# Cross-attention and a block-scaled FFN on eight cores: 46 constant matmuls and a new order on every engine

## The chip, the cores and the metric

The kernel runs on all eight cores of one Trainium2 chip. Each core takes 8 of the 64 batches and works alone; nothing is exchanged between cores. The metric is device time in microseconds (us) of the slowest core. A profiled execution also gives a span, from the first to the last instruction of a core. The engines are named TensorE (PE; its weight loads are PEld), VectorE (DVE), ScalarE (ACT), GpSimd (POOL) and SyncE (SP).

## The reference, cut to what matters

Per batch, x and ctx are matrices of 64 channels by 256 positions.

```python
q, k, v = proj(Wq, layernorm(x)), proj(Wk, ctx), proj(Wv, ctx)   # 8 heads of 8 channels
q, k    = rope(q), rope(k)                                        # rotates 4 of the 8
p       = softmax(q k^T / sqrt(8))                                # 256 x 256 per head
x       = x + proj(Wo, p v)
y       = q_act(layernorm(x))              # 32-wide blocks, shared power of two, few bits
inter   = silu(y @ q_w(w_gate)^T) * (y @ q_w(w_up)^T)             # 1024 wide
x       = x + q_act(inter) @ q_w(w_down)^T
```

`q_w` quantises the weights in the same block format, and the kernel does that on the chip as well.

## The kernel before, in words

A core's 8 batches form 4 pairs; two batches of 64 channels fill the 128 partitions. Each pair goes through the stages below, and stages of different pairs overlap.

**Projection and parts.** `normalise_x` (POOL) makes the layer norm, `project_qk` (PE, L581) makes q, k and their rotated partners with fp32 matmuls of 256 columns, in two halves; `evacuate_qk` (ACT) copies them out. For pair 0 the rotation and the cut into three bf16 parts is done by DVE (`first_rotation`, L1014), later by POOL. The parts are spread by DMA into `q_stack` and `k_stack`: for pair 0 tile by tile from two queues (`load_first_tiles`, L426; SP takes tiles 0 and 2, ACT's queue tiles 1 and 3), for later pairs through scratch memory.

**Scores, twice.** `scores(n)` (PE, L538) multiplies the parts for head pair n into the two banks S_BANK; `head_max(n)` (DVE, L862) reduces them to the negative row maximum. There are 64 of each, and `scores(n)` waits for the maximum n-2. After 8 maxima `cut_max` (DVE, four small steps, `cut_max(4n)` to `(4n+3)`) cuts them in parts, `turn_max` (PE) transposes them, `evacuate_max` (ACT) copies them, and `load_max_rows` (SP) puts them as rows into `q_stack`. `scores_t(n)` (PE, L553) then makes the transposed scores less the maximum into the two banks T_BANK, and `exp(n)` (ACT, L716) the probabilities. `pv` (PE, L565) multiplies by v.

**Output and FFN of a pair.** `evacuate_o` (ACT), `turn_out` (PE), `invert_sums` and `divide` (DVE), `turn_back` (PE), `evacuate_back` (ACT), `project_out` (PE), `residual` (DVE), the second layer norm (DVE and POOL), the quantisation of x (`x_amax` to `x_quantise`, DVE), `turn_xq`, `gate_up` (PE, L642, bf16, 512 columns), `gate` (ACT), `silu`, `inner` and the `inter_` steps (DVE) with `inner_scale` and `inner_quantise` (POOL; DVE for the last two halves, numbers 6 and 7), `turn_iq` (PE), `evacuate_iq` (ACT), `down` (PE, L662), `finish` (DVE, L1007) and the store. Most of PE's small outputs share the bank M2, and `take` (L531) makes the next user of a bank wait until the last one has been copied out.

**Weights.** They come in 6 chunks; the `w_` steps run on DVE, ACT and POOL beside the attention, and `turn_weights` transposes them on PE.

**Order.** The order of every engine is written out by hand: the table `AT` (L72) gives every stage instance a step, each engine runs through the steps from 0 to `STEPS`, and within a step through its stages in a fixed sequence. Engines wait for one another by semaphores alone, so a step is a place in an engine's queue and no time. An instruction that waits holds up all that stand behind it on its engine.

## Time and profile before

| | |
|---|---|
| Time, median of 3 runs | 140.51 us (140.01 to 141.4) |
| Profiled execution, its own time | 140.0 us |
| Span of its slowest core (core 4) | 137.3 us |
| Spans of the eight cores | 135.9 to 137.3 us |
| Busy, share of the span | DVE 83%, PE 73%, ACT 60%, POOL 59%, PE weight loads 37% |
| Mean granted TensorE clock | 0.864 to 0.885 |

The profiled execution takes 2.7 us more than the span of its slowest core; that is time before the first and after the last instruction. A granted clock of 1.00 is TensorE's higher level (2.4 GHz), 0.50 the lower one (1.2 GHz).

### The profile page before, as it was taken

What the parts mean: (1) busy time and instruction counts of PE and PEld (TensorE: products, weight loads), DVE (VectorE), ACT (ScalarE), POOL (GpSimd) and SP (SyncE); (2) the same over time, 40 slices, a digit from 0 to 9 for tenths busy, and PEclk for the clock granted to TensorE, in tenths of its full rate; (3) what the DMA queues carried; (4) which work ended last, traced back from release to release, by engine and by line L of the source; (5) the groups of instructions that cost most, each with busy time, mean ns of one, the idle gap of its engine ahead of it and who ended that gap; (6) DMA issues with size and microseconds to landing.
All of it is one profiled execution on the core that took longest, in us unless ns stands there. A gap on an engine that the chain in (4) does not pass through costs nothing.

```text
span 137.3 us, 2261 instructions; the slowest of 8 cores (135.9 to 137.3 us)
## 1 busy us (share of the span) xinstructions
PE 100.6 (73%) x700; PEld 51.2 (37%) x704; DVE 114.4 (83%) x265; ACT 81.9 (60%) x154; POOL 81.7 (59%) x73
## 2 busy tenths in 40 slices
PE   0081780954797789899999999798999848457652
PEld 0070660621162233346543565332443523213330
DVE  5609987399899999999999999998889487999911
ACT  4022640843249978888998998769799624124130
POOL 7504168898969948967919791482478357074000
PEclk9999555599559999999999999999999999985555
DMA  4899965327435833039131200000000010010011
GB/s 113 149 296 331 322 221 96 65 30 148 110 77 163 172 75 106 0 94 230 41 108 33 85 5 0 4 5 2 4 2 0 5 38 0 0 38 0 0 41 38
DMA packets 12931, 11.15 MB, mean 81 GB/s; under 512 B 1387, under 2 KB 11243, under 8 KB 12919
## 3 DMA queue, kind: packets, MB, share of 16 engines
q1 hardware_dynamic: 12023, 10.62, 29.1%
q10 hardware_dynamic: 896, 0.39, 1.7%
q8 instruction: 5, 0.08, 0.3%
q14 instruction: 7, 0.06, 0.1%
HBM read 7.21 MB, written 2.88 MB: 74 GB/s over the span
## 4 chain that ended last, share of the span: by engine, by line
PE 40%; DVE 29%; DMA 10%; ACT 8%; issue 7%; SPq 3%; POOL 1%; DVEq 0%; POOLq 0%
DVE nm L865 11%; PE ps L574 10%; PE ps L562 8%; PE ps L548 8%; DMA x_in<-in_x 6%; DMA k_stack<-parts_sb 4%; PE ps L619 3%; ACT probs L720 3%; PE ps L650 2%; PE ps L633 2%; DVE w_raw L399 2%; DVE w_am L1045 2%; PE ps L668 1%; ACT iq_t L756 1%; PE ps L590 1%
## 5 line engine op out<-in xcount | busy, mean ns | idle before, releaser
L865 DVE TENSOR_REDUCE nm<-ps 128x2 f32<-128x512 f32 x64 | 41.5, 682 | 4.4 <-PE ps L548 4.0
L720 ACT ACTIVATE probs<-ps 128x512 f32<-128x512 f32 x64 | 36.2, 602 | 5.3 <-PE ps L562 3.7
L548 PE MATMUL ps<-k_stack,q_stack 96*128 96x256 bf16 x128 | 25.0, 293 | 9.5 <-DVE nm L865 5.2
L562 PE MATMUL ps<-q_stack,k_stack 99*128 99x512 bf16 x64 | 22.5, 387 | 0.8 <-ACT probs L720 0.5
L574 PE MATMUL ps<-probs,v_sb 128*32 128x256 f32 x256 | 19.2, 389 | 0.0
L548 PEld LDWEIGHTS ps<-k_stack,q_stack 96*128 96x128 bf16 x128 | 10.1, 101 | 23.2 <-DVE nm L865 9.6
L1203 POOL TENSOR_TENSOR w_r<-w_raw,w_anchor 128x1024 bf16<-128x1024 f32 x6 | 12.8, 2130 | 10.0 <-DVE w_raw L399 10.0
L590 PE MATMUL ps<-xn,w_attn_sb 128*128 128x256 f32 x16 | 8.1, 601 | 11.0 <-POOL xn L1149 11.0
L1194 POOL TENSOR_TENSOR w_raw<-w_raw,w_inv 128x1024 f32<-128x1024 f32 x6 | 12.6, 2096 | 2.1 <-DVE w_inv L1055 2.0
L405 POOL TENSOR_TENSOR y<-inter,inv 128x512 f32<-128x512 f32 x6 | 6.5, 1082 | 12.0 <-DVE inv L997 12.0
L1208 POOL TENSOR_TENSOR w_q<-w_r,w_pow 128x1024 bf16<-128x1024 bf16 x6 | 11.6, 1928 | 1.4 <-DVE w_r L1066 1.4
L1045 DVE TENSOR_REDUCE w_am<-w_raw 128x32 f32<-128x1024 f32 x6 | 7.1, 1210 | 4.1 <-DMA w_raw<-in_w_gate 4.1
L783 ACT CAST parts_sb<-qk 128x768 bf16<-128x768 f32 (+1 forms) x8 | 5.8, 775 | 7.3 <-issue 4.6
L562 PEld LDWEIGHTS ps<-q_stack,k_stack 99*128 99x128 bf16 x64 | 5.8, 98 | 10.5 <-ACT probs L720 5.0
L766 ACT ACTIVATE qk_raw<-ps,tables_sb 128x256 f32<-128x256 f32 x8 | 3.4, 471 | 10.0 <-PE ps L590 10.0
L590 PEld LDWEIGHTS ps<-xn,w_attn_sb 128*128 128x128 f32 x16 | 4.4, 312 | 12.3 <-issue 7.5
L756 ACT COPY iq_t<-ps 128x512 bf16<-128x512 bf16 x8 | 4.7, 588 | 6.7 <-PE ps L659 6.7
L574 PEld LDWEIGHTS ps<-probs,v_sb 128*32 128x32 f32 x256 | 5.6, 108 | 7.9 <-issue 5.7
L411 POOL TENSOR_TENSOR iq<-r,pow 128x512 bf16<-128x512 fp8e4 x6 | 6.5, 1082 | 2.4 <-DVE r L1004 2.4
L399 DVE TENSOR_TENSOR w_raw<-w_raw,w_anchor 128x1024 f32<-128x1024 f32 x6 | 7.2, 1208 | 0.0
L590 PE MATMUL ps<-c_in,w_attn_sb 128*128 128x256 f32 x16 | 7.2, 545 | 0.0
L797 ACT ACTIVATE tanh_sb<-ps 128x512 f32<-128x512 f32 x8 | 4.8, 605 | 3.8 <-PE ps L650 3.8
(96 smaller groups left out, 201.5 us busy)
## 6 DMA issues: line engine op xcount, KB each, us to landing
parts_scratch<-parts_sb SPq DMA_DIRECT2D x12, 192.0 KB, 3.6
q_stack<-parts_scratch SPq DMA_DIRECT2D x12, 96.0 KB
k_stack<-parts_scratch SPq DMA_DIRECT2D x6, 192.0 KB
w_raw<-in_w_gate SPq DMA_DIRECT2D x2, 512.0 KB, 7.4
w_raw<-in_w_up SPq DMA_DIRECT2D x2, 512.0 KB, 9.0
w_raw<-in_w_down SPq DMA_DIRECT2D x2, 512.0 KB, 9.4
x_in<-in_x SPq DMA_DIRECT2D x4, 128.0 KB, 8.4
c_in<-in_ctx SPq DMA_DIRECT2D x4, 128.0 KB, 8.2
```

The lines of the kernel that those rows point to most:

```text
L399: ops.tensor_tensor(y, y, w_anchor[:, c % 2, :], ALU.add).then_inc(done, 1)
L405: ops.tensor_tensor(blocks(y2[:, n, :]), blocks(inter[:, n, :]), spread(inv2[:, n, :], 16), ALU.mult).then_inc(done, 1)
L548: mm = nc.tensor.matmul(ps[:, S_BANK + hh, qt * T:(qt + 1) * T], q_stack[0:STACK_ROWS, slot, hh, tile, qt * P:(qt + 1) * P], k_stack[0:STA ...
L562: nc.tensor.matmul(ps[:, T_BANK + kt, :], k_stack[0:SHIFT_ROWS, slot, tile, kt * P:(kt + 1) * P], q_stack[0:SHIFT_ROWS, slot, :, tile, :], ...
L574: mm = nc.tensor.matmul(ps[32 * j:32 * j + 32, O_BANK, g * T:(g + 1) * T], v_sb[:, p % 2, kt, 8 * b + 4 * g + j, :], probs[:, quad % 2, j ...
L590: nc.tensor.matmul(ps[:, M0 + i // 2, (i % 2) * T:(i % 2 + 1) * T], w_qk[:, i, :], src, start=True, stop=True).then_inc(s_qkp, 1)
L720: nc.scalar.activation(probs[:, (n // 4) % 2, (n // 2) % 2, n % 2, :], ps[:, T_BANK + n % 2, :], ACT.Exp, scale=HD ** -0.5).then_inc(s_exp, 1)
L865: nc.vector.tensor_reduce(nm[:, b, NM.index("maximum"), at:at + NQ], ps[:, S_BANK + n % 2, :].rearrange("p (q k) -> p q k", q=NQ), AX.X, A ...
L1045: nc.vector.tensor_reduce(chunk(w_am, c, SCALES), blocks(chunk(w_raw, c)), AX.X, ALU.max, apply_absolute_value=True).then_inc(s_wam, 1)
L1194: nc.gpsimd.tensor_tensor(blocks(chunk(w_raw, c)), blocks(chunk(w_raw, c)), spread(chunk(w_inv, c, SCALES), SCALES), ALU.mult).then_inc(s_ ...
L1203: nc.gpsimd.tensor_tensor(w_r[:, c % 2, :], chunk(w_raw, c), w_anchor[:, c % 2, :], ALU.subtract).then_inc(s_wr, 1)
L1208: nc.gpsimd.tensor_tensor(blocks(chunk(w_q, c)), blocks(w_r[:, c % 2, :]), spread(chunk(w_pow, c, SCALES), SCALES), ALU.mult).then_inc(s_w ...
```

## The change

A function `keep_busy` is added on PE. It multiplies the identity (`ident`) by 512 columns of ones into the first bank of T_BANK; nobody reads the result. The table gets a row `busy` with 46 entries. The first 30 come ahead of the first use of that bank by `scores_t`; the first of them waits for the two constants. The 31st waits for the last `exp`. No other call waits for anything, and none signals anything. The 46 calls stand in PE's queue as follows: 5 ahead of `project_qk(0)`, 6 between the two `project_v` of the first two pairs and `scores(0)`, 5 between `scores(0)` and `scores(1)`, 1 behind `scores(3)`, 2 behind the first half of pair 2's `project_qk`, 5 behind `scores(8)`, 3 behind `scores(9)`, 2 behind `scores(14)`, 1 behind `scores(15)`; then 3 behind `down(0)`, 2 and 3 on either side of the second `gate_up` of pair 3, 1 behind its last `gate_up`, 3 and 4 on either side of `turn_iq(5)`.

Every other row of the table gets new steps too (SP's commands keep their sequence). The places at which the sequence differs and of which the text below speaks:

- PE: `scores(0)`, `scores(1)`, first half of pair 2's `project_qk`, `scores(2)`, `scores(3)`, second half, `scores(4)` becomes `scores(0)`, 5 busy, `scores(1)` to `scores(3)`, 1 busy, first half, 2 busy, `scores(4)` to `scores(8)`, 5 busy, second half. At the end `gate_up(7)`, `pv` 28, 29, `turn_iq(1)`, `pv` 30, 31 becomes `pv` 28, 29, the last `scores_t`, `turn_weights(4)`, `gate_up(7)`, `pv` 30, `turn_iq(1)`, `pv` 31.
- DVE: `w_power(0)` and `w_inverse(0)` leave the `first_rotation` steps and stand behind them. `ln1_stats(3)` and `ln1_moments(3)` go from ahead of the first maximum to behind the second, `ln1_scales(3)` behind the eighth; `w_round(0)` goes from behind the third maximum to behind the eighth. `x_scaled(2)` and `inter_inverse(3)` go from behind `invert(3)` to ahead of it. `finish(1)` and `x_quantise(3)` go ahead of `silu(5)`. `finish(2)` goes from behind `inner_quantise(6)` to ahead of it.
- ACT: the second `evacuate_max` goes from behind the seventh `exp` to behind the first. The copies of pair 2's `project_qk` go behind the DMA commands of `load_first_tiles` for batch 1.

```diff
 AT = {
...
+    "busy": (
+        0, 1, 2, 3, 4, 24, 25, 26, 27, 28, 29, 31, 32, 34, 35, 36, 40, 42, 43, 49, 50, 51, 52, 53, 58, 59, 60, 67, 68,
+        70, 281, 282, 283, 306, 307, 309, 310, 311, 314, 316, 317, 318, 320, 321, 322, 324,
+    ),
...
-    "project_qk": (3, 4, 13, 15, 31, 34, 53, 58),
+    "project_qk": (6, 7, 15, 18, 41, 54, 73, 74),
...
-    "turn_iq": (246, 254, 272, 275, 297, 298, 309, 310),
-    "down": (262, 278, 304, 311),
+    "turn_iq": (261, 270, 290, 292, 315, 319, 329, 330),
+    "down": (279, 294, 325, 331),
...
-    "inter_round": (238, 241, 269, 270, 292, 296, 306, 309),
-    "inner_quantise": (242, 250, 270, 271, 294, 297, 307, 310),
-    "finish": (266, 286, 308, 311),
+    "inter_round": (253, 266, 285, 286, 312, 313, 326, 329),
+    "inner_quantise": (256, 267, 286, 288, 313, 315, 328, 330),
+    "finish": (282, 301, 327, 331),
...
-STEPS = 312
+STEPS = 332
+EARLY_BUSY = 30
...
+            def keep_busy(i):
+
+                if i == 0:
+                    pe.wait_ge(s_ident, 4)
+                    pe.wait_ge(s_one, 1)
+                elif i == EARLY_BUSY:
+                    pe.wait_ge(s_exp, 8 * BATCHES)
+                nc.tensor.matmul(ps[:, T_BANK, :], ident[:, :], ones[:, 0:2 * T], start=True, stop=True)
+
             for step in range(STEPS):
+                for i in due(step, "busy"):
+                    keep_busy(i)
                 for n in due(step, "scores_t"):
                     scores_t(n)
```

## Rows read from the trace of the kernel before

**Rows 1.** The page, part 2: busy tenths in 40 equal slices, clock below.

```profile
DVE  5609987399899999999999999998889487999911
...
PEclk9999555599559999999999999999999999985555
```

**Rows 2.** Windows of core 4: length, busy by engine (x instructions), clock, DMA.

```profile
80.00:100.00 20.00, 18.74 (x168) 8.42 (x169) 18.92 (x53) 16.43 (x33) 9.70 (x9) 1.00 0.01 2
...
24.00:27.00 3.00, 2.69 (x9) 1.96 (x10) 1.29 (x2) 2.52 (x3) 2.41 (x3) 0.50 0.46 76
...
123.50:137.30 13.80, 7.40 (x36) 3.85 (x34) 7.76 (x18) 2.94 (x5) 1.81 (x2) 0.50 0.06 20
```

**Rows 3.** The chain that ended last, in order of time: start, length, what.

```profile
18.21 6.05 DMA k_stack<-parts_sb
24.30 1.03 PE ps L548 x4
25.34 1.71 PE ps L590 x4
...
131.45 0.60 PE ps L659 x4
...
132.80 1.88 PE ps L668 x8
134.70 0.42 DVE out_sb L1011
```

**Rows 4.** Timeline around the first scores: start, length, instruction, idle before.

```profile
18.88 0.43 DVE L851 BATCH_NORM_STATS2 bn<-x_in 128x6 f32<-128x256 f32 x1
...
19.64 1.19 PE L599 MATMUL ps<-w_attn_sb,c_in 128*128 128x128 f32 x4 [0.55 <-ACT v_sb L745]
...
20.28 0.30 DVE L855 BATCH_NORM_AGGREGATE mv<-bn 128x2 f32<-128x6 f32 x2
...
24.30 1.03 PE L548 MATMUL ps<-k_stack,q_stack 96*128 96x256 bf16 x4 [3.47 <-DMA k_stack<-parts_sb]
...
24.95 1.29 DVE L865 TENSOR_REDUCE nm<-ps 128x2 f32<-128x512 f32 x2 [1.78 <-PE ps L548]
...
27.48 0.69 DVE L865 TENSOR_REDUCE nm<-ps 128x2 f32<-128x512 f32 x1 [1.25 <-PE ps L548]
...
37.26 1.29 DVE L865 TENSOR_REDUCE nm<-ps 128x2 f32<-128x512 f32 x2 [0.36 <-PE ps L548]
```

**Rows 5.** Core 7's timeline, its first scores.

```profile
23.57 1.03 PE L548 MATMUL ps<-k_stack,q_stack 96*128 96x256 bf16 x4 [5.11 <-DMA k_stack<-parts_sb]
```

**Rows 6.** Timeline of core 4: the same operations at the two clocks.

```profile
116.85 0.60 PE L650 MATMUL ps<-up_t,xq_t 128*128 128x512 bf16 x2
...
123.11 1.04 PE L650 MATMUL ps<-gate_t,xq_t 128*128 128x512 bf16 x2 [0.98 <-DVE hg L974]
...
117.29 1.04 PE L668 MATMUL ps<-down_t,iq_t 128*128 128x256 bf16 x8
...
114.70 0.38 PE L659 MATMUL ps<-ident,iq 128*128 128x128 bf16 x4 [0.24 <-POOL iq L411]
```

**Rows 7.** Timeline where pair 3 leaves the attention.

```profile
107.01 1.07 PE L574 MATMUL ps<-probs,v_sb 128*32 128x256 f32 x16
...
107.11 0.59 ACT L756 COPY iq_t<-ps 128x512 bf16<-128x512 bf16 x1 [0.56 <-PE ps L659]
...
108.15 0.59 ACT L726 COPY o_sb<-ps 128x512 f32<-128x512 f32 x1 [0.45 <-PE ps L574]
...
109.91 0.36 DVE L909 RECIPROCAL inv_sums<-ps 128x32 f32<-128x32 f32 x1 [2.07 <-PE ps L619]
...
110.53 0.42 DVE L916 TENSOR_TENSOR o_q<-ps,inv_sums 128x256 f32<-128x256 f32 x1
```

**Rows 8.** Timeline of the tail.

```profile
129.53 0.42 DVE L1011 SCALAR_TENSOR_TENSOR out_sb<-ps,x 128x256 f32<-128x256 f32 x1
...
130.32 0.69 DVE L411 TENSOR_TENSOR iq<-r,pow 128x512 bf16<-128x512 fp8e4 x1
```

More of the change, by code:

```diff
@@ L118 @@
-    "evacuate_weights": (108, 123, 180, 189, 252, 261),
[3 rows of a table added]
+    ),
+    "evacuate_qk": (7, 8, 18, 21, 57, 58, 83, 85),
+    "first_tiles": (23, 46),
+    "high": (14, 37, 66, 96),
+    "middle": (16, 45, 72, 116),
+    "evacuate_v": (22, 59, 149, 193),
+    "evacuate_max": (65, 80, 105, 135, 163, 186, 220, 241),
+    "evacuate_o": (99, 134, 164, 182, 215, 238, 256, 272),
+    "evacuate_back": (157, 205, 255, 284),
+    "evacuate_xq": (222, 246, 286, 303),
+    "gate": (225, 232, 252, 262, 289, 298, 307, 312),
@@ L119 @@
+    "evacuate_iq": (264, 271, 290, 293, 317, 321, 330, 331),
+    "evacuate_weights": (126, 144, 199, 212, 268, 276),
     "max": (
[3 rows of a table removed]
[3 rows of a table added]
     ),
     "cut_max": (
[L125 to L132 removed]
@@ L167 @@
-    "ln1_rstd": (2, 10, 29, 36),
-    "ln2_rstd": (171, 207, 252, 275),
-}
-STEPS = 312
+        53, 54, 55, 59, 72, 73, 77, 78, 95, 98, 99, 102, 118, 119, 129, 130, 146, 149, 158, 160, 170, 171, 176, 177,
+        201, 203, 210, 217, 229, 230, 235, 237,
+    ),
+    "ln1_stats": (3, 9, 23, 38),
+    "ln1_moments": (4, 10, 24, 39),
+    "ln1_scales": (5, 12, 31, 50),
+    "invert": (148, 191, 244, 280),
+    "divide": (150, 200, 246, 281),
+    "residual": (172, 218, 258, 288),
+    "ln2_stats": (178, 223, 260, 289),
```

108 lines of the change are left out of this document (45 added, 63 removed), and 24 rows, old and new, of the table AT.

## The prediction

> **What bounds the kernel now.** I read the page's slices first. DVE is at eight tenths or more from slice 9 to slice 31, and TensorE's granted clock is at its lower level in three places: slices 5 to 8, 11 to 12 and the last four [rows 1]. The windows then say what the lower clock can cost. In the dense middle the clock is at 1.00 anyway, and DVE works 18.92 of 20 us with PE at 18.74 and ACT at 16.43 [rows 2]: DVE bounds the middle, the clock has nothing to give there, and a new order can win only what DVE stands idle, about 1 us in 20. From 24 to 27 DVE works 1.29 of 3 us, and from 123.5 on 7.76 of 13.8, both at 0.50 [rows 2]. So the money lies at two ends, and the chain agrees: at the front it goes over the landing of the first tile, four matmuls of scores and four of pair 2's projection; at the back over the last `turn_iq`, `evacuate_iq`, `down(3)` at 1.88 and `finish(3)` [rows 3]. The timeline shows the front stall: DVE waits 1.25 us for PE before its third maximum, because half a projection stands between the scores [rows 3, 4].
>
> The profiled execution took 140.0 us; the median of the three runs is 0.5 above it. The sum is made against 140.0.
>
> **The price of one constant matmul.** The trace of before has none. The nearest rows are `gate_up`'s two 512-column bf16 matmuls: 0.60 at 1.00 and 1.04 at 0.50 [rows 6]. What does not scale cancels in the difference of 0.44, which is two matmuls' worth of half their low price: 0.22 each at the high clock, 0.44 at the low one. All 46 are 10 us of PE at high and 20 at low, so where they stand decides. Since they wait for nothing, one that stands ahead of work already due delays it by its full price.
>
> **First 11.** Five run on the constants before the first projection, when PE has nothing to do until the layer norm is there: cost nothing. Six (1.3 or 2.6 us) stand behind `project_v(1)`, ahead of `scores(0)`. PE waits there 3.47 us for the first tile's DMA, 5.11 on core 7 [rows 4, 5], which covers them on these cores. Taking two DVE steps out of the rotation could start that DMA some 0.25 us earlier; but the landing comes 6.05 us after the last command's start [rows 3], most of it transfer beside other traffic, so I count 0 and keep 0 to -0.25 for the range.
>
> **Between the first scores.** Taking the projection away from in front of `scores(2)` gives back the stall of 1.25. In return five constants now stand between `scores(0)` and `scores(1)`: 1.1 or 2.2 us, plus the two matmuls of `scores(1)` (0.25 or 0.5, from four in 1.03 at low [rows 4]). DVE has one maximum, 0.65 (two in 1.29), to fill it: a new stall of 0.7 at high, 2.05 at low. Besides, `ln1_stats(3)`, `ln1_moments(3)` and `ln1_scales(3)` (0.43, 0.15, about 0.1) ran inside the 1.78 us in which DVE waited for the first scores [rows 4]; behind the first maxima they cost their 0.7. Sum: -1.25 + 0.7 + 0.7 = +0.15 at high, +1.5 at low. At low the projection half (1.71 [rows 3]) and three constants (1.3) ahead of `scores(4)` outlast the two maxima before it, for up to 0.7 more. Which clock? Before, it was still low from 24 to 27 [rows 2] after PE had stood. The six constants shorten this stand to 3.47 - 2.6 = 0.9 us on core 4, but leave 2.5 on core 7, and the slowest core makes the time. I take **+0.9**, between the ends, because the rows show both kinds of core; range +0.15 to +2.2.
>
> **To the end of the early constants.** The other 11 early ones stand behind `scores(8)`, `scores(9)`, `scores(14)` and `scores(15)`, where PE has been waiting for maxima; at high they fit (five are 1.1 us, two maxima 1.3). They keep the clock up for the second projection half and `turn_max`, and the stall of 0.36 at 37.26 [rows 4] goes: **-0.3**. ACT's `exp(1)` now waits behind the second `evacuate_max`, which hangs on all 16 maxima and eight cuts. ACT then starts its row of exponentials some 2 us late, with 3.6 us to spare per 20 in the middle [rows 2]: **0**, range ±0.5. The same ±0.5 covers the rest of the new middle.
>
> **Leaving the attention.** `pv` 28 and 29 no longer stand behind `exp(63)`. Of the 16 matmuls of `pv` that took 1.07 ahead of the last `evacuate_o` [rows 7] only half is left behind `turn_iq(1)`; `evacuate_o(7)` can start when `evacuate_iq(1)` ends (107.11 + 0.59) instead of at 108.15: -0.45. Two DVE steps move from between `invert(3)` and `divide(3)` into the 2.07 us in which DVE waits there; `divide` follows `invert` after 0.3 instead of 0.62 [rows 7]: -0.3. Three constants behind `down(0)` are 0.66 in a gap of about 0.6: +0.1 (+0.7 at low). Together **-0.65**. From there DVE is nearly full to the end of `inner_quantise(7)` at 131.01, so this arrives there whole.
>
> **The tail.** `finish(2)` ahead of `inner_quantise(6)` lets `turn_iq(6)` start at once, so that its copy is out of M2 when `inner_quantise(7)` ends (130.32 + 0.69); before, `turn_iq(7)` started 0.44 later, at 131.45 [rows 3, 8]: **-0.35**. If 16 late constants keep the clock at 1.00 to the end, `down(3)` takes 1.04 instead of 1.88 and the last `turn_iq` 0.38 instead of 0.60 [rows 3, 6]: **-1.05**. What is queued behind `finish(2)`: both last quantisations. `down(2)` has to be done by `inter_round(6)`'s end, about 128; at high it is. At low the four constants ahead of it (1.8) and its own 1.86 end near 129.8, and DVE waits 1.5. Range of the tail -1.4 to +1.2.
>
> The four transposes of `turn_iq` are shorter at the high clock, 0.38 against 0.60 [rows 3, 6], so I count them. The Trainium skill, "TensorE: Matmul & The Clock Gate", Part 4 (PE-mode transpose), says of transposes that the full rate does not engage for them; by it the tail would keep 0.2 of this, and the row decides against it.
>
> **Sum.** +0.9 - 0.3 - 0.65 - 0.35 - 1.05 = -1.45, so 138.55 by the profiled execution. As runs of before lie up to 1.4 above it and the median 0.5, I add 0.35 and predict **138.9 us**. Bounds: all best 140.0 - 0.25 + 0.15 - 0.36 - 0.5 - 0.75 - 1.4, near 137; all worst 140.5 + 2.2 + 0.5 + 1.2 with nothing won, 144.4.
>
> **Rivals.**
> 1. *The clock is already high at the first scores* on every core. For it: 0.9 us of stand on core 4 is little. Against: 2.5 on core 7. The front then costs 0.15: 138.1.
> 2. *The clock pays little, the order nothing.* What is won on the chain by the clock is 1.05 at the tail and 0.3 early; +0.9 at the front takes most of it back, and the moves before `turn_out(3)` gain nothing if ACT's late start is handed on to `exp(63)`. That gives 140.5 - 0.45 = 140.05. For it: the middle is full on all three engines [rows 2]. The Trainium skill, "TensorE: Matmul & The Clock Gate", Part 1 (The HAM clock gate), tells modellers to reckon the clock's warm-up at under 1% of a kernel's span; by that rule this rival is the likely one. The rows speak for a larger share: 0.50 over the whole last 13.8 us.
> 3. *Slower: constants at the low clock stand ahead of work that is due.* One mechanism, two places: five ahead of `scores(1)` and the projection half ahead of `scores(4)` (+2.2), four ahead of `down(2)` with `finish(2)` in front of the quantisations (+1.5), nothing won on `down(3)`. 140.5 + 2.2 - 0.65 - 0.35 + 1.5 = 143.2, and with 1.5 at the front and 1.0 at the tail 142.0. It decides if PE's clock is at 0.50 when `scores(0)` starts and again at 126. For it: before, it was so at both [rows 2].
> 4. *The constants don't move the clock at all* and fit in the gaps: the order alone, -0.65 and -0.35, against +0.9: 140.4.
>
> **Chances.** Forecast 0.40, rival 1 0.15, rival 2 0.22, rival 3 0.16, rival 4 0.07. A measurement of this kernel can tell about 1%, so faster means under 139.1, slower over 141.9. The forecast lies close to that bound; with its uncertain front I give 0.28 of its 0.40 to faster, 0.12 to within 1%. Rival 1 is faster (0.15); rivals 2 and 4 are within (0.26 of 0.29, 0.02 faster, 0.01 slower); rival 3 slower (0.15, 0.01 within). Sum: faster 0.45, same 0.39, slower 0.16. The range for 8 in 10 reaches from 136.8, the best sum, to 141.7, half way into rival 3.
>
> **What would show it.** The granted clock in the stretches 24 to 28, 34 to 41 and 123 to the end; two `gate_up` matmuls of pair 3 at 0.60; `down(3)` near 1.04. DVE's wait ahead of its second maximum (0.7 or 2.05) and none ahead of the third and fourteenth. `invert(3)` some 0.45 earlier from the first scores, `divide(3)` 0.3 behind it. `turn_iq(7)` within 0.1 of `inner_quantise(7)`'s end, and DVE without a wait ahead of `finish(2)`. The prediction is wrong if the middle, from the sixteenth maximum to the last `exp`, comes out longer or shorter by over 1 us: I counted no gain there.

## The result and the profile after

The changed kernel takes 142.56 us (median of 5 runs, 141.57 to 144.72), the kernel before beside it 140.08 (139.6 to 141.4, 5 runs): 1.0152 times as long, with a 95% interval of 1.0098 to 1.0207. It is slower, by 2.1 us by this ratio; the prediction was 138.9 and its range ended at 141.7. Ratios leave disturbed runs out (half of the chip longer at a lower clock, or over 1.5% above the kernel's fastest), medians are over all runs shown, and the profiled execution of after (141.57 us) is a disturbed one, so from it I use what is the same on several cores or comes back in E1, E4, E9 or E16.

The two slices of the page that answer to [rows 1], of the slowest core (core 2, span 139.8 us): busy tenths of VectorE in 40 slices, and below them TensorE's granted clock.

```profile
DVE  5639991679998999588999999997995695999951
PEclk9999599599959999569999999999999999999996
```

Two things are to be seen. The low clock at both ends, which was to be removed, is gone but for short stretches (slices 5, 8 and 12, and the very end); and there is a new low stretch in slices 17 and 18, where the old kernel's clock stood at its upper level and VectorE now has a 5 and an 8 instead of nines.

To compare stages over the cores I take the starts of single instructions from the trace, in us:

| stage | before, median of 8 cores | after, 8 cores |
|---|---|---|
| first instruction to first maximum | 24.16 | median 23.44 |
| first maximum to `exp(15)` | 33.38 | 33.05 to 35.55, median 33.95 |
| `exp(15)` to `exp(63)` | 46.63 (46.58 to 46.65) | 48.89 to 48.91 on four cores, 50.52 to 50.76 on four |
| `exp(63)` to fourth `residual` | 9.08 | 8.76 on all |
| fourth `residual` to last `finish` | 20.58 (20.56 to 21.08) | 18.92 or 18.93 on five, 19.38 to 19.93 on three |
| first maximum to last `finish`, slowest core | 110.28 | 113.51 |

So the tail gained as forecast, the front cost little, and the middle, counted at nothing, lost 2.3 us on every core and 3.9 to 4.1 on half of them.

The span of the slowest core grew by 2.5 us (137.3 to 139.8), the profiled executions' own times by 1.6 (140.0 to 141.57). The rest lies outside the spans, and the prediction had no term for it: the time of a run exceeds the span of its slowest core by 1.7 to 1.9 us in every run of after and of all kernels below with the late constants, by 1.75 to 3.1 us in those of before and E1, which have none (median of before 2.6 to 2.7). Some 0.9 us of what the late constants win is there; why, no run shows.

The windows of after, core 3, whose clock was up all through: from `exp(15)` to `exp(63)` and its three parts, with `exp(31)` and `exp(47)` between. Columns: length, busy of PE, PEld, DVE, ACT, POOL (x instructions), clock, DMA share, GB/s.

```profile
57.15:106.04 48.89, 47.55 (x411) 22.32 (x408) 45.39 (x111) 40.71 (x79) 31.23 (x22) 1.00 0.17 43
57.15:73.88 16.73, 16.07 (x142) 7.97 (x138) 16.21 (x35) 14.23 (x27) 12.46 (x8) 1.00 0.41 98
73.88:91.97 18.09, 17.61 (x160) 8.47 (x156) 17.56 (x43) 14.22 (x28) 8.85 (x6) 1.00 0.08 24
91.97:106.04 14.07, 13.86 (x114) 5.88 (x114) 11.62 (x35) 12.27 (x26) 9.93 (x9) 1.00 0.01 3
```

And core 7 of after, 8 us with the clock up and the 8 us behind them.

```profile
44.00:52.00 8.00, 6.42 (x57) 2.50 (x57) 7.78 (x15) 7.05 (x14) 6.19 (x6) 1.00 0.64 130
52.00:60.00 8.00, 7.82 (x39) 2.66 (x39) 5.86 (x15) 4.75 (x10) 5.82 (x4) 0.59 0.17 50
```

In the second row TensorE is full at a clock of 0.59 and gets 39 matmuls done where it did 57 in the first, and VectorE, nearly full in the middle of before [rows 2], works 5.86 of 8 us: for these microseconds TensorE is the bound.

### The profile page after: what moved, and what is told of

Its sections match the earlier page's. It is cut to its first block, busy times and chain, and to the rows that moved or that the text cites. A ratio compares the mean times of both kernels' runs of the same rounds, so it can differ in the third digit from the quotient of the medians.

```text
span 139.8 us, 2352 instructions; the slowest of 8 cores (136.4 to 139.8 us)
## 1 busy us (share of the span) xinstructions
PE 110.4 (79%) x744; PEld 54.3 (39%) x750; DVE 114.4 (82%) x265; ACT 81.7 (58%) x154; POOL 80.6 (58%) x73
## 4 chain that ended last, share of the span: by engine, by line
PE 47%; DVE 31%; issue 7%; ACT 6%; DMA 4%; POOL 2%; SPq 1%; DVEq 0%; POOLq 0%; ACTq 0%
DVE nm L881 11%; PE ps L579 10%; PE ps L567 9%; PE ps L553 8%; DMA k_stack<-parts_sb 4%; PE ps L595 3%; PE ps L624 3%; DVE q_stack L1085 3%; ACT probs L736 2%; PE ps L695 2%; PE ps L655 2%; PE ps L685 2%; ACT iq_t L772 2%; DVE w_raw L404 2%; DVE w_am L1061 2%
## 5 line engine op out<-in xcount | busy, mean ns | idle before, releaser
L736 ACT ACTIVATE probs<-ps 128x512 f32<-128x512 f32 x64 | 35.5, 601 | 6.3 <-PE ps L567 5.8
L553 PE MATMUL ps<-k_stack,q_stack 96*128 96x256 bf16 x128 | 25.7, 294 | 7.7 <-DVE nm L881 3.9
L567 PE MATMUL ps<-q_stack,k_stack 99*128 99x512 bf16 x64 | 23.9, 410 | 1.2 <-DMA q_stack<-nm_t 0.6
L579 PE MATMUL ps<-probs,v_sb 128*32 128x256 f32 x256 | 20.0, 404 | 0.0
L553 PEld LDWEIGHTS ps<-k_stack,q_stack 96*128 96x128 bf16 x128 | 10.2, 102 | 22.6 <-DVE nm L881 9.0
L695 PE MATMUL ps<-ones,ident 128*128 128x512 bf16 x44 | 14.0, 432 | 2.9 <-POOL ident L1234 2.8
L1210 POOL TENSOR_TENSOR w_raw<-w_raw,w_inv 128x1024 f32<-128x1024 f32 x6 | 11.9, 1985 | 0.0
L595 PE MATMUL ps<-xn,w_attn_sb 128*128 128x256 f32 x16 | 7.0, 532 | 5.1 <-POOL xn L1165 5.1
L567 PEld LDWEIGHTS ps<-q_stack,k_stack 99*128 99x128 bf16 x64 | 6.0, 100 | 12.2 <-ACT probs L736 7.4
L579 PEld LDWEIGHTS ps<-probs,v_sb 128*32 128x32 f32 x256 | 5.7, 110 | 7.5 <-issue 4.8
L1160 POOL TENSOR_TENSOR rstd<-var,minus_half 128x1 f32<-128x1 f32 x4 | 2.9, 717 | 10.0 <-DVE var L876 10.0
```

The lines of the kernel that those rows point to most:

```text
L553: mm = nc.tensor.matmul(ps[:, S_BANK + hh, qt * T:(qt + 1) * T], q_stack[0:STACK_ROWS, slot, hh, tile, qt * P:(qt + 1) * P], k_stack[0:STA ...
L567: nc.tensor.matmul(ps[:, T_BANK + kt, :], k_stack[0:SHIFT_ROWS, slot, tile, kt * P:(kt + 1) * P], q_stack[0:SHIFT_ROWS, slot, :, tile, :], ...
L579: mm = nc.tensor.matmul(ps[32 * j:32 * j + 32, O_BANK, g * T:(g + 1) * T], v_sb[:, p % 2, kt, 8 * b + 4 * g + j, :], probs[:, quad % 2, j ...
L595: nc.tensor.matmul(ps[:, M0 + i // 2, (i % 2) * T:(i % 2 + 1) * T], w_qk[:, i, :], src, start=True, stop=True).then_inc(s_qkp, 1)
L695: nc.tensor.matmul(ps[:, T_BANK, :], ident[:, :], ones[:, 0:2 * T], start=True, stop=True)
L736: nc.scalar.activation(probs[:, (n // 4) % 2, (n // 2) % 2, n % 2, :], ps[:, T_BANK + n % 2, :], ACT.Exp, scale=HD ** -0.5).then_inc(s_exp, 1)
```

## The experiments

Each is a kernel of its own, timed against the kernel before on the same chip. E1 to E15 ran on four chips, on which before had medians of 140.2 to 140.7 us, so between kernels the ratios say more than the times. "Clock fell" counts the cores of the profiled execution whose clock was low for over 1 us between 44 and 108 us. The last three columns are medians over the cores of the stages above.

| kernel | time, us | ratio to before | clock fell | `exp` 15 to 63 | 63 to residual | to `finish` |
|---|---|---|---|---|---|---|
| before | 140.08 | 1 | 1 | 46.63 | 9.08 | 20.58 |
| after | 142.56 | 1.015 (1.010, 1.021) | 7 | 49.71 | 8.76 | 18.93 |
| E1 new order, no constants | 144.61 | 1.033 (1.028, 1.039) | 1 | 48.90 | 8.76 | 21.56 |
| E2 old order, 46 constants | 142.05 | 1.011 (1.006, 1.017) | 7 | 46.54 | 9.08 | 19.75 |
| E3 old order, 16 late constants | 140.43 | 1.000 (0.997, 1.004) | 2 | 46.64 | 9.08 | 20.98 |
| E4 after, 13 more constants | 142.53 | 1.017 (1.012, 1.022) | 4 | 48.90 | 8.76 | 19.82 |
| E5 after, three moves | 142.29 | 0.994 (0.988, 1.001) | 2 | 48.46 | 8.76 | 19.57 |
| E6 after, `cut_max` early | 145.14 | none | 5 | 48.90 | 8.76 | 19.76 |
| E7 after, two moves | 141.63 | 1.001 (0.994, 1.008) | 8 | 48.63 | 8.76 | 18.93 |
| E8 old order, new tail, 16 late | 137.95 | 0.985 (0.977, 0.994) | 0 | 46.64 | 9.08 | 19.49 |
| E9 new order, 16 late | 141.03 | 1.002 (0.998, 1.006) | 2 | 48.90 | 8.76 | 18.94 |
| E10 new until `exp(15)`, 46 | 142.54 | 1.013 (1.009, 1.018) | 7 | 47.92 | 9.08 | 19.77 |
| E11 new from `exp(15)`, 16 late | 143.58 | 1.020 (1.015, 1.025) | 5 | 51.03 | 8.76 | 18.94 |
| E12 E8 and the 30 early | 140.80 | 1.002 (0.998, 1.006) | 3 | 46.63 | 9.08 | 19.28 |
| E13 new from `exp(47)`, 16 late | 139.01 | 0.990 (0.985, 0.994) | 3 | 47.07 | 8.76 | 18.94 |
| E14 new from `exp(31)`, 16 late | 139.41 | 0.993 (0.990, 0.996) | 1 | 47.73 | 8.76 | 18.94 |
| E15 E8 and 11 early | 137.76 | 0.980 (0.974, 0.985) | 1 | 46.63 | 9.08 | 19.02 |
| E16 after, `x_scaled(2)` later | 141.77 | one run, before 141.70 | 6 | 48.90 | 8.94 | 19.67 |

### E1, E2, E3: order and constants apart

```diff
 AT = {
-    "busy": (
...
+    "busy": (),
```

> The changed kernel without any of its 46 constant matmuls: the new order alone. Theory H (holes): the new order makes PE stand at two places of the middle (about 41 and 51 us), the clock then falls in the dense stretch behind on some cores, and the slowest core makes the time; the constants don't cause that. It expects 142 to 144 us, the clock at 0.50 somewhere between 36 and 60 on several cores, and a tail as slow as before the change. Rival C (the constants are the cost, since they stand ahead of work that is due): 139.5 to 140.5, clearly under the changed kernel's 142.6. Rival O (the order costs its 2 us on every core, whatever the clock): 142 to 143, with all cores within 1.5 us of one another.

144.61 us: the new order alone is slower than before by 3.3%, by more than the change as a whole, and above what H and O had expected. From `exp(15)` to `exp(63)` every core takes 48.9 us with no constant in the kernel, although the clock fell on one core alone: the 2.3 us are the order's, as O had it. The constants give back 2.6 us in the tail (21.56 to 18.93). Rival C, by which the constants are the cost of it all, falls.

E2 is the table of before with 46 constants at the places that answer to those of the change.

```diff
 AT = {
+    "busy": (0, 0, 0, 0, 0, 21, 21, 21, 21, 21, 21, 29, 29, 29, 29, 29, 34, 35, 35, 40, 40, 40, 40, 40, 43, 43, 43, 52, 52, 53, 263, 263, 263, 290, 290, 291, 291, 291, 296, 298, 298, 298, 299, 299, 299, 299,),
```

> The kernel before, in its old order, with the same 46 constants at the corresponding places of PE's queue (5 ahead of the first projection, 6 ahead of the first scores, 5 between the first two scores, 14 more up to the sixteenth scores, 16 at the end). H: the middle of the old order has no hole, so the clock stays at 1.00 from 41 to 112; the tail gains about 1.0, the five constants between the first scores cost 0 to 1.5: 139.0 to 140.3. C: 141.5 to 143. O: as H.

142.05 us, where 139 to 140.3 had been expected: a miss. The middle behind `exp(15)` is that of before, but `exp(15)` itself comes at 33.67 us after the first maximum on the one core without a fall and at 35.0 to 38.0 on the others. So the falls are not a matter of the new order, and theory H, which had expected none here, misses.

E3 keeps the last 16 of these alone.

```diff
+    "busy": (263, 263, 263, 290, 290, 291, 291, 291, 296, 298, 298, 298, 299, 299, 299, 299,),
...
+EARLY_BUSY = 0
```

> The kernel before with the 16 late constants alone. H: the clock is at 1.00 up to the last down projection, which takes 1.04 us instead of 1.86; nothing else moves: 138.9 to 139.4. C: the constants ahead of the last transposes and of down(2) delay DVE: 140.0 to 141. O: as H.

140.43 us, a miss too. The timeline of E3's TensorE, core 1 and core 4 (start, length, instruction, idle before), shows how the 16 fail in the old order of the tail. Core 1:

```profile
129.94 0.38 PE L661 MATMUL ps<-ident,iq 128*128 128x128 bf16 x4 [2.14 <-DVE out_sb L1021]
131.09 0.58 PE L661 MATMUL ps<-ident,iq 128*128 128x128 bf16 x4 [0.77 <-ACT iq_t L766]
132.44 1.87 PE L670 MATMUL ps<-down_t,iq_t 128*128 128x256 bf16 x8 [0.77 <-ACT iq_t L766]
```

Core 4:

```profile
129.14 0.38 PE L661 MATMUL ps<-ident,iq 128*128 128x128 bf16 x4 [1.82 <-DVE out_sb L1021]
130.29 0.38 PE L661 MATMUL ps<-ident,iq 128*128 128x128 bf16 x4 [0.77 <-ACT iq_t L766]
131.44 1.10 PE L670 MATMUL ps<-down_t,iq_t 128*128 128x256 bf16 x8 [0.77 <-ACT iq_t L766]
```

TensorE stands about 2 us ahead of `turn_iq(6)` on both. On core 1 the clock has fallen when the last `down` starts (1.87), on core 4 only near its end (1.10). That and the transposes are 1.0 of the 2.2 us between the two tails (21.63 and 19.41). The other 1.2 were lost earlier: on core 1 the clock was low from 120.2 to 123.6 as well, on core 4 it wasn't; five of the constants, ahead of `gate_up` matmuls, took 2.55 us on core 1 and 1.40 on core 4. Core 0, which fell at 120 but held the clock to the end, takes 20.32. The tail takes 21.6 to 21.8 us on four cores and 19.3 to 19.7 on three, and the slowest makes the time.

### E4: the stand of TensorE filled

```diff
+                elif i == EARLY_BUSY + 5:
+                    pe.wait_ge(s_qke, 14)
+                elif i == EARLY_BUSY + 10:
...
+                bank = T_BANK
+                if EARLY_BUSY <= i < EARLY_BUSY + 10:
+                    bank = O_BANK if i < EARLY_BUSY + 5 else M0
```

> The changed kernel with 13 more constants: 3 ahead of the sixteenth scores, 5 behind pair 3's projection (into the bank of pv, not yet in use) and 5 between scores(26) and scores(27) (into a bank that stands free there). H: the clock stays at 1.00 from 36 to 60 on all or nearly all cores, the spans of the cores draw together, and the time falls from 142.6 to 139.8 to 141. C: the further constants cost more: 143 or above. O: 142 to 143, no change.

142.53 us, no gain. The clock still fell on cores 0, 2, 6 and 7, and on the four others the middle took 48.90 us all the same: theory H, by which the fallen clock is the whole of the loss, is refuted here. There are two losses: the order's, on every core, and the clock's, on some.

### E5, E6, E7: the two longest waits of ScalarE, and `turn_max(1)`

In after, ScalarE's `evacuate_o(1)` ahead of `exp(18)` and `evacuate_weights(2)` ahead of `exp(38)` wait longest, and TensorE stands at `turn_max(1)` for `cut_max(7)`. E6 moves `cut_max` (6) and (7) forward, E7 `pv(7)` and `evacuate_weights(2)`, E5 all three.

```diff
-        90, 95, 96, 97, 113, 119, 126, 132, 148, 150, 157, 159, 171, 174, 177, 178, 199, 200, 208, 214, 222, 224, 233,
+        90, 95, 96, 97, 113, 119, 126, 126, 148, 150, 157, 159, 171, 174, 177, 178, 199, 200, 208, 214, 222, 224, 233,
...
-    "evacuate_weights": (126, 144, 199, 212, 268, 276),
+    "evacuate_weights": (126, 144, 204, 212, 268, 276),
...
-        53, 54, 55, 59, 72, 73, 77, 78, 95, 98, 99, 102, 118, 119, 129, 130, 146, 149, 158, 160, 170, 171, 176, 177,
+        53, 54, 55, 59, 72, 73, 73, 73, 95, 98, 99, 102, 118, 119, 129, 130, 146, 149, 158, 160, 170, 171, 176, 177,
```

> The changed kernel with three of its places moved back towards the old order: on VectorE `cut_max` (6) and (7) stand directly behind `cut_max` (5), ahead of `w_power` (4), `w_round` (1) and `w_amax` (5); on TensorE `pv` (7) stands with `pv` (6), ahead of `scores` (36) and (37) and `turn_max` (3); on ScalarE `evacuate_weights` (2) stands behind `exp` (39). All 46 constants stay. Theory W (two waits in ScalarE's written order cost 2.3 us at the full clock on every core: `evacuate_o` (1) ahead of `exp` (18) waits 1.5 us for `pv` (7), `evacuate_weights` (2) ahead of `exp` (38) waits 1.4 us for `turn_weights` (2); and TensorE standing up to 2 us at `turn_max` (1) is what lets the clock fall around 45 to 55 us): from `exp` (15) to `exp` (63) it takes 46.4 to 47.2 us instead of 48.9, the clock falls in the middle on at most two cores, and the time is 139.0 us (138.2 to 140.0). Rival D (ScalarE's exps are held by something else, and the waits only move to the next instruction): 48 us or more from `exp` (15) to `exp` (63), 142 us. Rival F (the clock falls there whatever stands ahead of it, since pair 1's stacked operands land too late): `scores` (16) waits 0.6 to 3.4 us for the transfer instead, falls on three cores or more, and 140.3 us with the 2.3 us of ScalarE gained.

> The changed kernel with `cut_max` (6) and (7) directly behind `cut_max` (5) on VectorE, nothing else. Theory W: `turn_max` (1) then waits under 0.5 us on every core, the clock falls between 44 and 60 us on at most two cores, from `exp` (15) to `exp` (63) it still takes 48.9 us on the cores whose clock stays up, and the time is 141.2 us (140.5 to 141.8). Rival F: TensorE stands there all the same, waiting for pair 1's stacked keys, the clock falls on three cores or more, 142.5 us.

> The changed kernel with `pv` (7) beside `pv` (6) on TensorE and `evacuate_weights` (2) behind `exp` (39) on ScalarE, nothing else. Theory W: from `exp` (15) to `exp` (63) 46.4 to 47.2 us on the cores whose clock stays up, against 48.9; the clock falls around 50 us on as many cores as in the changed kernel (four of eight); 140.3 us (139.6 to 141.2). Rival D: 48 us or more between these exps, 142.5 us.

ScalarE's waits between `exp(15)` and `exp(63)` (who waited for whom: us in total, times, longest), after, core 3:

```profile
ACT probs L736 <- PE ps L567: 2.8, 7, 0.9
ACT o_sb L742 <- PE ps L579: 1.7, 2, 1.5
ACT up_t L827 <- PE ps L685: 1.4, 1, 1.4
```

E5, core 6:

```profile
ACT probs L736 <- PE ps L567: 3.6, 7, 1.1
ACT o_t L748 <- PE ps L632: 0.6, 1, 0.6
ACT up_t L827 <- PE ps L685: 0.4, 1, 0.4
ACT o_sb L742 <- PE ps L579: 0.3, 1, 0.3
```

The two waits went from 3.1 us to 0.7, and the stage from 48.90 to 48.46: 0.4 of 2.3 us came back, and `exp` and `o_t` wait longer instead. Rival D is right and theory W wrong: these waits were for the most part where the loss surfaced, not where it came from. In E5 `exp(15)` comes at 32.97 instead of 33.95 and the clock fell on two cores; its runs lie at 138.6 to 143.04 with a median of 142.29, above before's 140.18, so it is no gain (its ratio rests on three of the ten). E7, without the move of `cut_max`, has the same 48.46 us on its three best cores, 141.63 us, and a fall on all eight: rival D again. E6, with 140.12 to 146.82 in four runs, gave no ratio and is inconclusive; the clock fell on five cores, so moving `cut_max` alone does not hold it.

### E8, E9: the new tail on the old order, the new order without the early constants

E8 has the order of before on every engine up to the fourth `residual`, that of after from there, and the 16 late constants.

```diff
 AT = {
+    "busy": (281, 282, 283, 306, 307, 309, 310, 311, 314, 316, 317, 318, 320, 321, 322, 324,),
...
-    "turn_iq": (246, 254, 272, 275, 297, 298, 309, 310),
+    "turn_iq": (246, 254, 290, 292, 315, 319, 329, 330),
...
-    "finish": (266, 286, 308, 311),
+    "finish": (282, 301, 327, 331),
```

> The order of before on every engine up to the fourth residual, the changed kernel's order on every engine from there, with the last 16 of the constants and none of the first 30. Theory W (the new order of the tail and its constants belong together and are worth about 1 us, all loss is in the middle): the fourth residual 89.0 to 89.5 us after the first maximum as before, 19.4 us from there to the last `finish` instead of 20.5, 139.1 us (138.6 to 139.7). Rival P (late constants lose the clock here too, as they did in the old order of the tail, where it fell at about 126 us on five cores): 20.3 us or more on most cores, 140.2 us.

137.95 us, faster than both kernels. The tail takes 18.9 to 19.8 us on every core. So the order of the tail and its constants need one another: the constants alone win nothing (E3: 20.98), the order alone loses (E1: 21.56), both win 1.1 us (E8) to 1.65 (after). Most of the rest of E8's gain lies outside the spans, 1.8 to 1.9 us against a median of 2.7.

E9 takes the first 30 constants out of after, and keeps the rest.

```diff
-        0, 1, 2, 3, 4, 24, 25, 26, 27, 28, 29, 31, 32, 34, 35, 36, 40, 42, 43, 49, 50, 51, 52, 53, 58, 59, 60, 67, 68,
-        70, 281, 282, 283, 306, 307, 309, 310, 311, 314, 316, 317, 318, 320, 321, 322, 324,
+    "busy": (281, 282, 283, 306, 307, 309, 310, 311, 314, 316, 317, 318, 320, 321, 322, 324,),
```

> The changed kernel without the first 30 constants; the last 16 stay. Theory V (the front 30 trade one loss for another: they raise the clock at the first scores and in return let it fall in the dense stretch from 42 to 60 us on some cores, a matter of chance per core, and the slowest core decides): 142.4 us (141.6 to 143.2), the same as the changed kernel; the fourth residual 90.5 to 93 us after the first maximum, and 19.4 us from there to the last `finish`, against 21.5 with no constants at all. Rival S (the front constants are what loses, in the new order as in the old): 140.5 us. Rival C (they are a gain in the new order): 144 us.

141.03 us: rival S (140.5) is nearer than theory V (142.4). The early constants cost 1.3% in the new order too (1.002 to 1.015).

### E10, E11, E13, E14: where in the middle the new order loses

E11, E13 and E14 run the old order through `exp` 15, 47 and 31, what is left in the new one, with the late constants; E10 runs the new order through `exp(15)`, then the old one, with all 46. Their tables are put together from the two, engine by engine, with every instruction's rank as its step; of E11, E13 and E14 against after:

```diff
-    "turn_iq": (261, 270, 290, 292, 315, 319, 329, 330),
+    "turn_iq": (195, 204, 217, 218, 233, 237, 243, 244),
...
-    "finish": (282, 301, 327, 331),
+    "finish": (209, 227, 250, 254),
...
-STEPS = 332
-EARLY_BUSY = 30
+STEPS = 255
+EARLY_BUSY = 0
```

> All 46 constants; on every engine the changed kernel's order through `exp` (15) (about 57 us), then what is left in the order of before, and from the fourth residual on the changed kernel's order again. Theory V: from `exp` (15) to `exp` (63) 46.6 us, as before the change, instead of 48.9, the clock still falls in the middle on about half of the cores, 140.4 us (139.4 to 141.2). Rival M (the loss of 2.3 us is not in the order behind `exp` (15), but follows from what the start leaves undone): 48 us or more between these exps, 142.3 us.

> The last 16 constants and none of the first 30; on every engine the order of before through `exp` (15), then what is left in the changed kernel's order to the end. Theory V: the clock stays up in the middle on all cores as it did before the change, from `exp` (15) to `exp` (63) it takes 48.9 us, the fourth residual comes 91.2 us after the first maximum, 140.1 us (139.5 to 140.7), that is 2.2 us above the old order with the new tail. Rival M: 46.6 to 47.5 us between these exps, 138.2 us.

> The order of before through `exp` (47) on every engine, what is left in the changed kernel's order, the last 16 constants and none of the first 30. Theory L (the new order loses between `exp` (15) and `exp` (47), where VectorE and TensorE stand for under 1 us of 17, and gains behind): 46.6 us less 0.9, so 45.8 from `exp` (15) to `exp` (63), 8.76 from there to the fourth residual, 136.8 us (136.3 to 137.5), under the 137.95 of the old order with the new tail. Rival J (changing over costs about 1 us wherever it is done, as it did at `exp` (15)): 46.6 us or more, 137.9 us or more.

> The same with the change-over at `exp` (31). Theory L: from `exp` (15) to `exp` (31) 15.1 us as before, from there to `exp` (47) 18.1 as in the new order (old: 16.6), 47.3 us from `exp` (15) to `exp` (63), 138.4 us (137.8 to 139.2). Rival J: 18.5 us or more in that stretch, and TensorE so far behind or ahead there that the clock falls on some cores, 140 us or more. If the loss is in exp(15) to exp(31) alone: 16.6 us in that stretch, 137 us.

From `exp(15)` to `exp(63)`, on a core whose clock was up: E10 (core 2), E11 (core 0), E13 (core 1), E14 (core 5), one fence each, and of E13 and E14 the part in which they change over.

```profile
57.70:105.61 47.91, 45.36 (x398) 22.22 (x397) 44.73 (x112) 41.02 (x80) 32.46 (x22) 1.00 0.18 44
```

```profile
56.50:106.46 49.96, 47.30 (x407) 21.86 (x406) 46.19 (x113) 40.66 (x78) 28.19 (x21) 1.00 0.16 42
```

```profile
56.81:103.87 47.06, 46.11 (x407) 22.14 (x406) 44.04 (x113) 40.48 (x78) 30.36 (x21) 1.00 0.17 45
88.50:103.87 15.37, 15.04 (x133) 6.35 (x126) 13.22 (x37) 12.26 (x26) 9.92 (x9) 1.00 0.01 2
```

```profile
57.22:104.94 47.72, 46.74 (x407) 21.94 (x406) 44.05 (x113) 40.77 (x78) 29.31 (x21) 1.00 0.17 44
72.29:90.88 18.59, 17.81 (x158) 8.44 (x150) 18.04 (x47) 15.26 (x30) 9.54 (x7) 1.00 0.08 24
```

E15 has the old order here, with the same late constants. Its core 1 over the whole and the three parts:

```profile
55.97:102.60 46.63, 45.52 (x397) 21.81 (x395) 44.27 (x114) 40.92 (x79) 29.56 (x21) 1.00 0.18 45
55.97:71.04 15.07, 15.07 (x140) 7.62 (x142) 14.40 (x34) 13.25 (x26) 9.85 (x6) 1.00 0.43 108
71.04:87.66 16.62, 16.00 (x146) 8.17 (x138) 16.43 (x45) 14.97 (x29) 10.59 (x7) 1.00 0.10 27
87.66:102.60 14.94, 14.45 (x123) 6.02 (x115) 13.44 (x38) 12.70 (x27) 9.12 (x9) 1.00 0.01 2
```

Against after's core 3: the first part is 1.66 longer in the new order, the second 1.47, the last 0.87 shorter. Each part keeps its length whatever stands ahead of it, but for the crossing: behind the new start E10's second and third part take 16.62 and 14.94, as in E15, and behind the old start E11's take 18.09 and 14.06, as in after. So rival M falls: the loss sits in the order of these two parts.

In the first two parts both VectorE and TensorE are full and have more to do in after: VectorE is busy all but 1.1 us and works 2.94 us more (16.21 + 17.56 against 14.40 + 16.43), TensorE all but 1.1 and 2.61 more (16.07 + 17.61 against 15.07 + 16.00). ScalarE works 40.7 us over the stage in the one and 40.9 in the other: it has no more to do, it stands 2.5 us longer. Which of the two full engines holds the stage is told by the chain of work that ended last, share by line: core 4 of before in its first part, then core 3 of after in its first and second. L574 (L579 in after) is `pv`, L562 (L567) `scores_t`, L548 (L553) `scores`, "DVE nm" the maxima; "issue" is time in which an engine waited for nothing that the profile shows.

```profile
by line: PE ps L574 29.3%; PE ps L562 26.1%; PE ps L548 22.6%; PE ps L619 5.8%; PE ps L680 3.0%; PE ps L599 3.0%; PE ps L633 2.9%; PE ps L609 2.2%; PE ps L627 2.0%; issue 1.8%; ACT probs L720 1.6%
by line: PE ps L579 19.7%; DVE nm L881 18.8%; PE ps L553 13.8%; PE ps L567 12.1%; DVE w_anchor L1079 7.5%; ACT probs L736 6.5%; PE ps L624 5.2%; issue 5.1%; PE ps L685 3.7%; PE ps L604 3.6%; PE ps L638 2.6%; PE ps L632 2.2%; PE ps L614 2.0%
by line: PE ps L579 28.2%; PE ps L567 23.7%; PE ps L553 17.8%; PE ps L655 5.4%; PE ps L685 5.2%; PE ps L624 4.8%; issue 4.3%; ACT probs L736 3.4%; PE ps L604 2.5%; PE ps L632 2.1%; PE ps L614 1.9%; PE ps L644 1.5%; ACT o_sb L742 0.1%
```

In before VectorE isn't on it, although it works 14.40 of these 15.07 us: TensorE holds the middle, with no idle time in this part (15.07 of 15.07). In after VectorE has a quarter of the first part and nothing of the second. What the order gives TensorE there can be read from the table: between the 16th and the 48th `scores_t` it has 4 more `scores`, 2 more `pv`, one more `turn_weights` and one `gate_up` less. And 0.92 of VectorE's 1.81 us more in the first part is one step of the weights that began while GpSimd was at an instruction of its own, 1.34 us instead of 0.42:

```profile
58.27 1.34 DVE L1079 TENSOR_SCALAR w_anchor<-w_anchor 128x1024 bf16<-128x1024 bf16 x1
```

That is as far as the runs settle it: more work of two full engines stands ahead of the same `exp`, and the chain goes mostly over TensorE. Which move does most of it stays open. The crossings add their own cost, as rival J said: E11 takes 49.96 us on its best cores, more than the new order as a whole, and its clock fell on five cores; E10 takes 47.91 with the old middle. Nor is the new order's last part to be had by itself: E13, which enters it from the old order, takes 15.37 us there, against 14.07 in after and 14.94 in E15.

### E12, E15: which early constants do the harm

E12 is E8 with the 30 early constants of E2; E15 is E8 with the first 11 of them, those ahead of the first scores.

```diff
-    "busy": (281, 282, 283, 306, 307, 309, 310, 311, 314, 316, 317, 318, 320, 321, 322, 324,),
+    "busy": (0, 0, 0, 0, 0, 21, 21, 21, 21, 21, 21, 281, 282, 283, 306, 307, 309, 310, 311, 314, 316, 317, 318, 320, 321, 322, 324,),
```

> The old order up to the fourth residual with the new tail and its 16 constants, and added to it the first 30 constants in the gaps of the old order. Theory V: the clock is high at the first scores on most cores and falls between 37 and 52 us on five cores or more, where without the 30 it has risen for good by 42 us; the fourth residual 89.4 us after the first maximum on a core without such a fall and 90.4 to 93.5 with one; 140.6 us (139.6 to 141.8) against 137.95 without the 30. Rival N (the falls do not decide the slowest core): 138 us.

> The old order with the new tail and its 16 constants, and of the first 30 constants only the 11 that stand ahead of the first scores. Theory V (the clock falls in the dense stretch when it was kept up through the scores before it, which the 19 behind the first scores do): it still falls at 25 to 40 us as without constants and has risen by 45, 138.2 us (137.6 to 139.0). Rival B (the first 11 already shift it): a fall between 40 and 52 us on three cores or more, 140 us or more.

E12 takes 140.80 us, E15 137.76, 0.2% over and 2.0% under before on their chips. So the 19 behind the first `scores` lose 2.2%, some 3 us, and the first 11 do no harm (E8 is at 1.5% under). E15 is the fastest kernel of the study, 2.0% under before (0.974 to 0.985); its interval overlaps E8's, so that the 11 help is not shown.

Core 7 of E12 and core 7 of E8, in each the 8 us ahead of `scores(16)` and the 10 behind. E12:

```profile
34.00:42.00 8.00, 5.69 (x28) 2.77 (x26) 7.85 (x17) 4.34 (x9) 6.76 (x5) 1.00 0.42 108
42.00:52.00 10.00, 8.00 (x42) 2.99 (x46) 8.64 (x16) 6.24 (x12) 6.61 (x6) 0.66 0.52 121
```

E8:

```profile
34.00:42.00 8.00, 7.01 (x23) 3.43 (x23) 7.49 (x15) 3.47 (x7) 6.50 (x5) 0.57 0.44 109
42.00:52.00 10.00, 8.09 (x58) 3.04 (x58) 9.93 (x21) 8.61 (x18) 7.82 (x7) 1.00 0.56 128
```

TensorE's timeline there, E12 and then E8 (start, length, instruction, idle before):

```profile
40.10 0.59 PE L570 MATMUL ps<-c_in,w_attn_sb 128*128 128x256 f32 x2
...
43.66 0.39 PE L528 MATMUL ps<-k_stack,q_stack 96*128 96x256 bf16 x2 [2.75 <-DMA k_stack<-parts_scratch]
46.86 0.63 PE L528 MATMUL ps<-k_stack,q_stack 96*128 96x256 bf16 x2
```

```profile
39.19 1.06 PE L570 MATMUL ps<-c_in,w_attn_sb 128*128 128x256 f32 x2
42.18 0.39 PE L528 MATMUL ps<-k_stack,q_stack 96*128 96x256 bf16 x2 [0.24 <-DMA k_stack<-parts_scratch]
```

This is the loss by the clock in one picture. Without the early constants TensorE goes through the fourth projection at the low clock, two matmuls in 1.06 us, is nearly full (7.01 of 8), reaches `scores(16)` when pair 1's stacked keys have just landed, and has the upper level from there on. With them the projection takes 0.59, TensorE is ahead and stands 2.75 us for the same transfer, and its clock falls at the very point from which its work is due: 42 matmuls in 10 us instead of 58. The low stretch has not gone, it has moved from where it cost nothing to where it costs. In E12 the wait for the transfer is 1.8, 2.3 and 2.75 us on the three cores that fell (theory V had five) and 0 to 1.4 on the five others; `exp(15)` comes at 35.7 to 37.8 us on the three and 33.9 to 34.8 on the five. The wait does not decide alone: in E5 core 1 waited 2.1 us for that transfer and did not fall. In after itself the falls that lengthen the stage begin at 51.6 to 55.4 us, on four cores, behind waits of 0.95 to 1.3 us for a maximum or its rows; core 4 waited 1.26 there and did not fall. That they are of the same kind as E12's is likely, as E9, without the early constants, has none so late, but no run shows what decides.

### E16: `x_scaled(2)`

```diff
-    "x_scaled": (211, 240, 279, 298),
+    "x_scaled": (211, 240, 281, 298),
```

> The changed kernel with `x_scaled` (2) behind `divide` (3) on VectorE, nothing else; read by its stage from `exp` (63) to the fourth residual, which is 8.76 us on all cores of the changed kernel. Theory G (the 1.25 us of `x_scaled` (2) beside GpSimd's two multiplications of 1.1 us hold `invert` (3) back by about 0.4 us): 8.3 to 8.4 us from the last exp to the fourth residual, `x_scaled` (2) still above 0.6 us while GpSimd is at it. Rival T (TensorE's turned output is what `invert` (3) waits for, done at 110.48 on core 4): 8.7 us or more.

`invert(3)` comes 4.43 us after the last `exp` instead of 4.78, so what held it was `x_scaled(2)`, as G said; yet the fourth `residual` is 0.18 later, so G's time misses and T's (8.7 or more) holds, without its reason. E16, core 7, VectorE and TensorE:

```profile
110.51 0.70 DVE L973 TENSOR_TENSOR y<-xn,inv 128x256 f32<-128x256 f32 x1
111.13 0.41 DVE L1027 SCALAR_TENSOR_TENSOR out_sb<-ps,x 128x256 f32<-128x256 f32 x1
...
110.73 0.81 PE L695 MATMUL ps<-ones,ident 128*128 128x512 bf16 x3
111.69 0.41 PE L632 MATMUL ps<-ident_f,o_q 128*128 128x128 f32 x2
```

`divide(3)` is done at 110.59, but `x_scaled(2)` now stands ahead of `finish(0)` on VectorE. `turn_back(3)` writes the bank M2 that `finish(0)` reads, waits for it, and starts 0.15 behind its end at 111.54. The three constants on TensorE end at 111.54 too; the chain that ended last goes over `x_scaled(2)` and `finish(0)`, and no run separates the two.

## Why the prediction was wrong, point by point

**The front, +0.9 less 0.3: cheaper than forecast.** The timeline of after, core 4, at the first scores; it answers to [rows 4].

```profile
23.04 1.24 PE L695 MATMUL ps<-ones,ident 128*128 128x512 bf16 x5
...
24.55 0.69 DVE L881 TENSOR_REDUCE nm<-ps 128x2 f32<-128x512 f32 x1 [0.61 <-PE ps L553]
25.16 0.41 DVE L867 BATCH_NORM_STATS2 bn<-x_in 128x6 f32<-128x256 f32 x1
...
25.70 1.25 DVE L881 TENSOR_REDUCE nm<-ps 128x2 f32<-128x512 f32 x2
```

The five constants take 1.24 us (1.1 forecast at the high clock), the new stall is 0.61 (0.7), the moved statistics cost 0.55 (0.7), and the old stall of 1.25 ahead of the third maximum is gone. From the first maximum `exp(15)` came 0.57 us later, the first maximum 0.7 earlier; in E3 and E8, whose front is that of before, the same two medians lie 0.35 to 0.6 later and 0.4 to 0.55 earlier, so little of either is the change's. On seven cores these rows look as on core 4, with the clock at 1.00 at the five constants (rival 1's condition), while [rows 5] had made me take a value nearer the middle. On core 2, the slowest, the low clock came back between them: 1.75 us for the five, and a stall of 1.32.

**The middle, 0 ± 0.5: the step that failed.** It lost 2.27 us at the upper clock, and on four cores 1.6 to 1.9 more at the lower one. Three errors went into it. I gave ScalarE "3.6 us to spare" and looked at one moved instruction, `exp(1)`, and covered the rest of a new order on five engines by ± 0.5. The profile had said that VectorE and TensorE are both full there, 18.92 and 18.74 of 20 us [rows 2]; a place on a full engine has a price, and I didn't count what the new table puts ahead of `exp(47)`: 2.6 us more of TensorE's time and 2.9 of VectorE's. "DVE bounds the middle" was read from busy shares that differ by 0.18 us; the chain through that stretch lies on TensorE, with nothing of VectorE. And I took "the clock is at 1.00 anyway" as given, although it is a result of what comes before: in the kernel before TensorE reaches the dense stretch late and full. E12 against E15 prices that at 2.2% of the time. The Trainium skill, "TensorE: Matmul & The Clock Gate", Part 1 (The HAM clock gate), reckons with under 1% of a typical kernel's span for the warm-up; what this trace shows are falls behind the start, and they cost more.

**Leaving the attention, -0.65: half.** It measured -0.32. After, core 4:

```profile
109.70 1.25 DVE L973 TENSOR_TENSOR y<-xn,inv 128x256 f32<-128x256 f32 x1
110.87 0.34 DVE L925 RECIPROCAL inv_sums<-ps 128x32 f32<-128x32 f32 x1
111.25 0.42 DVE L932 TENSOR_TENSOR o_q<-ps,inv_sums 128x256 f32<-128x256 f32 x1
```

`divide(3)` follows `invert(3)` after 0.38, as said (0.62 before, [rows 7]). But the moved `x_scaled(2)`, which I had put into a gap of VectorE at its old length, takes 1.25 us there on all eight cores against 0.41 in before, and `invert(3)` starts behind it, not behind TensorE. The sum also left out what stands behind `divide(3)`: `turn_back(3)` waits for `finish(0)` (E16), which follows `divide(3)` on VectorE.

**The tail, -1.4: right in size where the clock holds.** It measured -1.65 on five cores and -0.65 to -1.2 on three, whose clock fell 1.5 to 3.5 us before the end of the last `finish`. After, core 4, answering to [rows 3, 8]:

```profile
129.32 0.41 DVE L1027 SCALAR_TENSOR_TENSOR out_sb<-ps,x 128x256 f32<-128x256 f32 x1
...
130.70 0.69 DVE L416 TENSOR_TENSOR iq<-r,pow 128x512 bf16<-128x512 fp8e4 x1
...
131.55 0.38 PE L664 MATMUL ps<-ident,iq 128*128 128x128 bf16 x4 [0.77 <-ACT iq_t L772]
...
132.70 1.03 PE L673 MATMUL ps<-down_t,iq_t 128*128 128x256 bf16 x8 [0.77 <-ACT iq_t L772]
```

`finish(2)` runs without a wait, `turn_iq(7)` starts 0.16 behind the end of `inner_quantise(7)`, the last `down` takes 1.03 and the transposes 0.38. The Trainium skill, "TensorE: Matmul & The Clock Gate", Part 4 (PE-mode transpose), says of transposes in TensorE's transpose mode that the full rate does not engage; E3's two cores show the pair again, 0.58 at the fallen clock and 0.38 at the other, and the rows decide for `turn_iq`.

**The rivals.** Rival 3 had the sign; its mechanism shows on core 2 alone at the place it named, and in none of the eight tails. What made the kernel slower I had listed nowhere: a low stretch that moves, and full engines that get more to do ahead of the same `exp`. That the time came out only 2.1 us above before owes something to the 0.9 us won outside the spans, which no term of mine held.
